# Input by a casting DMA, a last layer norm without its bf16 copy, stores on two queues, four side rows per head

## Chip, cores and metric

One Trainium2 chip, eight of its cores. Each core runs the same program on one of eight sequences of 2048 tokens with 1024 channels; there is no traffic between cores. The time is that of the slowest core, in microseconds.

## What is computed

Two transformer-like layers, each an attention and a feed-forward part, each part followed by a residual sum and a layer norm without gain (cut from the reference):

```python
x = L0_attn_x                                   # (8, 2048, 1024) fp32
x = _layernorm(x + _L0_attn_ref(x, Wq, Wk, Wv, Wo, bo), axis=-1)
x = _layernorm(x + _L0_ffn_ref(x, w_router, W1, b1, W2, b2), axis=-1)
x = _layernorm(x + _L1_attn_ref(x, time_decay, time_first, ...), axis=-1)
x = _layernorm(x + _L1_ffn_ref(x, w_r, b_r, W1, b1, W2, b2), axis=-1)

# _L0_attn_ref: 16 heads of 64, causal, with a linear distance penalty
scores = einsum('bhqd,bhkd->bhqk', q, k) - slopes[:, None, None] * dist
attn = softmax(where(causal, -inf, scores) / sqrt(64)); out = (attn @ v) @ Wo + bo
# _layernorm: (x - mean) / sqrt(var + 1e-5)
```

The two feed-forward parts choose half of the tokens by a router; layer 1's attention is a recurrence over time (WKV).

## The kernel before

x is kept transposed, channels on partitions: eight tiles XR0 to XR7 of 128 x 2048 in fp32 hold the residual stream through the whole program, and eight tiles XB0 to XB7 a bf16 copy for TensorE. One chunk (kc) is one such tile; a block of columns (tt) is 512 tokens.

The program is a list. `Em.op` and `Em.dma` append an instruction for one engine with the semaphore values it waits for; each engine plays its own instructions in the order in which they were appended. `Em.dma` uses a few semaphores in turn per issuing engine: four for SyncE, eight for GpSimd, one for ScalarE. A transfer waits, on the engine that issues it, until the earlier one on the same semaphore has landed. `Em.barrier` makes all engines wait for everything so far; one stands behind each part.

In order:

- `load_stream` (L183): SyncE issues the eight transfers of XR; behind each one's landing VectorE casts the tile into XB (L192).
- `l0_attn`: GpSimd's queue brings half of the weights WV (L368, fp32 in memory, bf16 in SBUF, cast by the transfer); 128 matmuls (L375) make V for 16 groups of 128 tokens, each the sum over the eight XB tiles, and the same again for the other half. Then eight pairs of heads. For each pair come the weights WQB and WKB (L409, L412), and for each head a small side input: the tiles QA and KA hold q and k in rows 0 to 63 and, in rows 64 to 66, three rows whose products add the distance penalty to the scores. QA's rows (augq) are loaded per head by SyncE for the even head and by ScalarE for the odd one (L420), KA's (augk, which is the same for all heads) once ahead of the loop (L425). The matmuls of Q and K (L441) are evacuated by VectorE (L450, L455) into QA and KA; then follow scores (L473), ScalarE's exponential (L482), on the diagonal a mask (L490), and the product with V (L501).
- `layernorm` (L219), called four times with the tags ln0 to ln3, `last=True` for ln3. VectorE casts all of XR to XB (L232). For each block of 512 columns: ScalarE squares each chunk (L243), TensorE sums XB (L248) and the squares (L256) over channels, VectorE and ScalarE make the factors on one partition (L269 to L292), TensorE spreads them (L296, L300), VectorE copies them out (L304, L307). Then eight chunks are multiplied (L313), shifted (L318) and cast into XB (L324), even chunks on VectorE and odd ones on GpSimd. The next block's squares read XR and its sums read XB, tracked by whole tile and not by column.
- `store_stream` (L198): SyncE issues eight stores of XR to yT (L205), each as soon as its tile's last write is done, and waits for all.

Of the kernel before, what the change touches and what calls it, by code (L numbers as in the profile page):

```python
# [10 lines left out]
BF16 = mybir.dt.bfloat16  # L11
# [5 lines left out]
T = 2048  # L17
NC = 8
H = 16
# [4 lines left out]
BF = ml_dtypes.bfloat16  # L24
# [115 lines left out]
class Build:  # L140
# [42 lines left out]
    def load_stream(self, xname):  # L183
        em = self.em
        self.XR = [self.sb(f"XR{kc}", [128, T]) for kc in range(NC)]
        self.XB = [self.sb(f"XB{kc}", [128, T], BF16) for kc in range(NC)]
        xT = self.dram_in(xname, [D, T])
        for kc in range(NC):
            src = xT.rearrange("(c p) t -> c p t", p=128)[kc]
            self.XR[kc].wrote(em.dma(  # L190
                "sync", lambda e, s=src, d=self.XR[kc]: e.dma_start(out=d.ap[:], in_=s)))
            tcb = em.op("vector", lambda e, k=kc: e.tensor_copy(  # L192
                self.XB[k].ap[:], self.XR[k].ap[:]),
                after=self.XR[kc].rdeps() + self.XB[kc].wdeps())
            self.XB[kc].wrote(tcb)
            self.XR[kc].read(tcb)

    def store_stream(self, yname):  # L198
        em = self.em
        yT = self.nc.dram_tensor(yname, [D, T], F32, kind="ExternalOutput").ap()  # L200
        toks = []
        for kc in range(NC):
            dst = yT.rearrange("(c p) t -> c p t", p=128)[kc]
            toks.append(em.dma(
                "sync", lambda e, d=dst, s=self.XR[kc]: e.dma_start(out=d, in_=s.ap[:]),  # L205
                after=self.XR[kc].rdeps()))
        self.em._push("sync", None, toks, None, 0)

# [10 lines left out]
    def layernorm(self, tag, last=False):  # L219
        em = self.em  # L220
# [10 lines left out]
        for kc in range(NC):  # L231
            tcb = em.op("vector", lambda e, k=kc: e.tensor_copy(  # L232
                self.XB[k].ap[:], self.XR[k].ap[:]),
                after=self.XR[kc].rdeps() + self.XB[kc].wdeps())
            self.XB[kc].wrote(tcb)
            self.XR[kc].read(tcb)
        for tt in range(NTT):
            col = tt * 512
            Psum, Psq = PsumL[tt % 2], PsqL[tt % 2]
            Pa, Pb = PaL[tt % 2], PbL[tt % 2]  # L240
            for kc in range(NC):
# [3 lines left out]
                    after=self.XR[kc].rdeps() + sq.wdeps())  # L245
# [4 lines left out]
                    start=(k == 0), stop=(k == NC - 1)),  # L250
# [20 lines left out]
                after=Psum.rdeps() + SR.wdeps())  # L271
# [38 lines left out]
            for kc in range(NC):  # L310
                tmp = TMP[(kc % 2) + 2 * (tt % 2)]
                eng = "vector" if kc % 2 == 0 else "gpsimd"
                u1 = em.op(eng, lambda e, t=tmp, k=kc, c=col: e.tensor_tensor(  # L313
                    t.ap[:], self.XR[k].ap[:, c:c + 512], ABS_.ap[:, 0:512], ALU.mult),
                    after=self.XR[kc].wdeps() + ABS_.rdeps() + tmp.wdeps() + [v1])
                tmp.wrote(u1)
                ABS_.read(u1)
                u2 = em.op(eng, lambda e, t=tmp, k=kc, c=col: e.tensor_tensor(  # L318
                    self.XR[k].ap[:, c:c + 512], t.ap[:], ABS_.ap[:, 512:1024], ALU.add),
                    after=[u1, v2] + ABS_.rdeps())  # L320
                self.XR[kc].wrote(u2)
                tmp.read(u2)
                ABS_.read(u2)
                u3 = em.op(eng, lambda e, k=kc, c=col: e.tensor_copy(  # L324
                    self.XB[k].ap[:, c:c + 512], self.XR[k].ap[:, c:c + 512]),
                    after=[u2] + self.XB[kc].wdeps())
                self.XB[kc].wrote(u3)
                self.XR[kc].read(u3)
        if not last:
            em.barrier()  # L330
        es.close()
# [2 lines left out]
    def l0_attn(self):  # L334
# [3 lines left out]
        wq = self.dram_in("Wqh", [NC, 128, 1024])  # L338
        wk = self.dram_in("Wkh", [NC, 128, 1024])
        m01d = self.dram_in("m01", [128, 4 * 512], BF16)  # L340
        augq = self.dram_in("augq", [H, 3, T], BF16)
        augk = self.dram_in("augk", [3, T], BF16)
        bspd = self.dram_in("biasp", [128, H * 19])

        M01 = self.sb("M01", [128, 4 * 512], BF16, esA)
# [68 lines left out]
            wkb.wrote(tk)  # L414

        def prefetch_bufs(hp, i):
            qa2 = [QA[0], QA[1]]
            h = 2 * hp + i
            qeng = "sync" if i == 0 else "scalar"
            ta = em.dma(qeng, lambda e, hh=h, b=qa2[i]: e.dma_start(  # L420
                out=b.ap[64:67, :], in_=augq[hh]), after=qa2[i].wdeps())
            qa2[i].wrote(ta)

        for i in range(2):
            tb = em.dma("sync", lambda e, b=KA[i]: e.dma_start(  # L425
                out=b.ap[64:67, :], in_=augk), after=KA[i].wdeps())
            KA[i].wrote(tb)

        for hp in range(H // 2):
            qa2 = [QA[0], QA[1]]  # L430
# [29 lines left out]
            for i in range(2):  # L460
                h = 2 * hp + i
                qa, ka = qa2[i], ka2[i]
                for qt in range(NTT):
# [4 lines left out]
                    def emit_S(kt):  # L468
                        psc = Psc[pbi[0] % 3]
                        pb = PB[pbi[0] % 3]  # L470
                        pbi[0] += 1
                        tmm = em.op("tensor", lambda e, P=psc, k=kt, q=qcol,
                                    kb=ka, qb=qa: e.matmul(  # L473
                            P.ap[:], kb.ap[0:67, k * 128:(k + 1) * 128],
                            qb.ap[0:67, q:q + 512], start=True, stop=True),
                            after=ka.rdeps() + qa.rdeps() + psc.wdeps())
                        ka.read(tmm)
                        qa.read(tmm)
                        psc.wrote(tmm)
                        dv = 4 * qt - kt  # L480
                        bcol = h * 19 + (dv + 3)
                        tex = em.op("scalar", lambda e, P=psc, b=pb, bc=bcol: e.activation(  # L482
                            b.ap[:], P.ap[:], AF.Exp, scale=0.125,
                            bias=BSP.ap[:, bc:bc + 1]),
                            after=psc.rdeps() + pb.wdeps() + BSP.rdeps())
                        psc.read(tex)
                        pb.wrote(tex)
                        j = kt - 4 * qt
                        if j >= 0:
                            tmk = em.op("vector", lambda e, b=pb, jj=j: e.tensor_tensor(  # L490
                                b.ap[:], b.ap[:], M01.ap[:, jj * 512:(jj + 1) * 512],
                                ALU.mult), after=pb.wdeps() + M01.rdeps())
                            M01.read(tmk)
                            pb.wrote(tmk)
                        pend.append((kt, pb))
# [754 lines left out]
def host_prep(inputs):  # L1250
# [59 lines left out]

    qloc = np.tile(np.arange(512, dtype=np.float64), NTT)
    kloc = np.tile(np.arange(128, dtype=np.float64), 16)
    augq = np.zeros((H, 3, T), np.float64)
    augk = np.zeros((3, T), np.float64)
    augk[0] = kloc
    augk[1] = 1.0
    augk[2] = 1.0
    biasp = np.zeros((128, H * 19), np.float32)
    for h in range(H):
        s = slopes[h]  # L1320
        vq = -s * qloc
        vqh = vq.astype(BF).astype(np.float64)
        augq[h, 0] = s
        augq[h, 1] = vqh
        augq[h, 2] = vq - vqh
        for dv in range(-3, 16):
            biasp[:, h * 19 + dv + 3] = -s * (128.0 * dv) / 8.0
    d["augq"] = augq.astype(BF)
# [54 lines left out]
```

How the kernel before makes its waits and increments, by code:

```python
            def body(e, _eng=eng_name):  # L103
                for (eng, waits, fn, inc) in self.q:
                    if eng != _eng:
                        continue
                    for (sem, v) in waits:
                        e.wait_ge(sem, v)
                    if fn is None:
                        continue
                    instr = fn(e)
                    if inc is not None:
                        instr.then_inc(*inc)
```

## Time and profile before

| | us |
|---|---|
| median of two timed runs (3519.16, 3554.71) | 3536.93 |
| profiled execution, its time | 3518.43 |
| its span, slowest core | 3516.9 |
| span of the fastest core | 3487.3 |

Busy in that span: TensorE 2238.2 us (64%), VectorE 1256.2 (36%), ScalarE 944.7 (27%), GpSimd 594.4 (17%).

All rows are of the slowest core (core 5) unless they say otherwise. Times in the rows are microseconds from the span's start, except "mean ns". PE is TensorE, PEld its weight load, DVE VectorE, ACT ScalarE, POOL GpSimd, SP SyncE; a q behind an engine's name marks its instruction queue, where DMAs are issued. PEclk is the TensorE clock that was granted, as a share of 2.4 GHz (0.5 is 1.2 GHz); DMA the mean busy share of the core's 16 DMA engines; GB/s what they wrote. Brackets behind an instruction hold the idle time ahead of it and what ended it.

### The profile page before, as it was taken

What the parts mean: (1) busy time and instruction counts of PE and PEld (TensorE: products, weight loads), DVE (VectorE), ACT (ScalarE), POOL (GpSimd) and SP (SyncE); (2) the same over time, 40 slices, a digit from 0 to 9 for tenths busy, and PEclk for the clock granted to TensorE, in tenths of its full rate; (3) what the DMA queues carried; (4) which work ended last, traced back from release to release, by engine and by line L of the source; (5) the groups of instructions that cost most, each with busy time, mean ns of one, the idle gap of its engine ahead of it and who ended that gap; (6) DMA issues with size and microseconds to landing.
All of it is one profiled execution on the core that took longest, in us unless ns stands there. A gap on an engine that the chain in (4) does not pass through costs nothing.

```text
span 3516.9 us, 28665 instructions; the slowest of 8 cores (3487.3 to 3516.9 us)
## 1 busy us (share of the span) xinstructions
PE 2238.2 (64%) x7902; PEld 825.1 (23%) x7902; DVE 1256.2 (36%) x1913; ACT 944.7 (27%) x1370; POOL 594.4 (17%) x584
## 2 busy tenths in 40 slices
PE   4767666766676347696958424566543869696942
PEld 1222222222222012232423101222201323242310
DVE  2333333333333733101010478876564310101146
ACT  0246444644460211020201112434421102020111
POOL 0000000000000420000000256654333000000025
PEclk9877787777778568898989656788856889798965
DMA  4000000000001035898989315111102589898832
GB/s 128 13 4 4 7 7 4 4 7 7 1 1 25 0 60 97 142 173 142 164 146 163 62 15 102 30 48 33 50 11 54 105 140 175 138 166 149 156 69 96
DMA packets 47027, 254.52 MB, mean 72 GB/s; under 512 B 4519, under 2 KB 13032, under 8 KB 19358
## 3 DMA queue, kind: packets, MB, share of 16 engines
q0 software_dynamic: 31104, 218.15, 36.4%
q1 hardware_dynamic: 15726, 34.44, 2.9%
q8 instruction: 74, 1.21, 0.1%
q14 instruction: 75, 0.61, 0.1%
q10 hardware_dynamic: 48, 0.10, 0.0%
HBM read 462.37 MB, written 12.60 MB: 135 GB/s over the span
## 4 chain that ended last, share of the span: by engine, by line
PE 41%; DMA 19%; DVE 18%; issue 8%; ACT 7%; POOL 5%; DVEq 0%; ACTq 0%; POOLq 0%; SPq 0%
PE P L801 10%; PE P L824 6%; DMA W2B<-W2g 5%; PE P L473 5%; DMA X2B<-W2g 5%; PE P L501 4%; PE P L441 4%; DMA W1B<-W1g 4%; ACT PBt L482 4%; DMA X1B<-W1g 3%; PE P L842 3%; PE P L1119 2%; PE P L577 2%; PE P L375 2%; DVE PBt L490 1%
## 5 line engine op out<-in xcount | busy, mean ns | idle before, releaser
L482 ACT ACTIVATE PBt<-P,BSP 128x512 bf16<-128x512 f32 x640 | 407.2, 691 | 412.0 <-PE P L473 407.6
L809 ACT ACTIVATE HB<-P,CP 128x512 bf16<-128x512 f32 x256 | 175.9, 687 | 1004.2 <-PE P L801 994.3
L501 PE MATMUL P<-PBt,VT 128*65 128x512 bf16 x640 | 315.2, 496 | 93.0 <-DVE PBt L490 77.5
L473 PE MATMUL P<-QA,KA 67*128 67x512 bf16 x640 | 304.8, 511 | 8.1 <-DVE KA L450 8.0
L801 PE MATMUL P<-XB,W1B 128*128 128x512 bf16 x1024 | 255.6, 396 | 42.0 <-DMA W1B<-W1g 40.8
L801 PE MATMUL P<-XB,X1B 128*128 128x512 bf16 x1024 | 255.7, 396 | 35.9 <-DMA X1B<-W1g 35.8
L490 DVE TENSOR_TENSOR PBt<-PBt,M 128x512 bf16<-128x512 bf16 x256 | 108.6, 425 | 331.8 <-ACT PBt L482 331.6
L765 DVE SCALAR_TENSOR_TENSOR F0T<-P,CP,GBF 128x512 f32<-128x512 f32 x32 | 23.9, 746 | 533.4 <-PE P L824 325.4
L1209 DVE SCALAR_TENSOR_TENSOR F1T<-P,CP,XR 128x512 f32<-128x512 f32 x32 | 23.9, 747 | 511.5 <-PE P L824 317.2
L842 PE MATMUL P<-HB,X2B 128*128 128x512 bf16 x384 | 130.3, 508 | 107.8 <-DMA X2B<-W2g 97.5
L842 PE MATMUL P<-HB,W2B 128*128 128x512 bf16 x384 | 125.6, 494 | 110.8 <-DMA W2B<-W2g 108.4
L1031 PE MATMUL P<-XB,KTA 128*128 128x512 bf16 x256 | 77.0, 451 | 157.9 <-ACT EKb L1038 103.6
L248 PE MATMUL P<-XB,OC 128*1 128x512 bf16 x128 | 72.1, 563 | 164.4 <-DVE XB L324 97.7
L824 PE MATMUL P<-HB,X2B 128*128 128x512 bf16 x640 | 163.0, 388 | 4.3 <-DMA X2B<-W2g 4.1
L824 PE MATMUL P<-HB,W2B 128*128 128x512 bf16 x640 | 162.2, 387 | 1.5 <-DMA W2B<-W2g 1.4
L501 PEld LDWEIGHTS P<-PBt,VT 128*65 128x65 bf16 x640 | 83.5, 130 | 326.0 <-issue 325.7
L801 PEld LDWEIGHTS P<-XB,W1B 128*128 128x128 bf16 x1024 | 102.4, 101 | 181.0 <-issue 74.9
L801 PEld LDWEIGHTS P<-XB,X1B 128*128 128x128 bf16 x1024 | 102.8, 102 | 173.3 <-issue 66.2
L409 POOL DMA_DIRECT2D WQB<-Wqh x8 | 4.2, 528 | 681.0 <-PE P L441 638.8
L441 PE MATMUL P<-XB,WQB 128*128 128x512 bf16 x256 | 84.3, 489 | 50.6 <-DVE QA L455 44.4
L1119 PE MATMUL P<-RWK,OTB 128*128 128x512 bf16 x256 | 67.4, 429 | 49.8 <-DMA OTB<-ot_bf 25.4
L441 PE MATMUL P<-XB,WKB 128*128 128x512 bf16 x256 | 60.4, 378 | 58.2 <-DVE KA L455 43.5
(259 smaller groups left out, 3043.1 us busy)
## 6 DMA issues: line engine op xcount, KB each, us to landing
W2B<-W2g POOLq DMA_DIRECT2D x64, 1024.0 KB, 10.3
X2B<-W2g POOLq DMA_DIRECT2D x64, 1024.0 KB, 10.2
W1B<-W1g POOLq DMA_DIRECT2D x32, 1024.0 KB, 13.8
X1B<-W1g POOLq DMA_DIRECT2D x32, 1024.0 KB, 13.0
XR<-xT SPq DMA_DIRECT2D x8, 1024.0 KB
RTA<-rt_bf SPq DMA_DIRECT2D x32, 256.0 KB
OTB<-ot_bf SPq DMA_DIRECT2D x8, 1024.0 KB
yT<-XR SPq DMA_DIRECT2D x8, 1024.0 KB
```

Source lines behind the costliest of these rows:

```text
L248: tm = em.op("tensor", lambda e, k=kc, c=col: e.matmul(Psum.ap[0:1, :], self.OC.ap[:], self.XB[k].ap[:, c:c + 512], start=(k == 0), stop=( ...
L441: mm = em.op("tensor", lambda e, k=kc, w=wbuf, P=Ps, c=col: e.matmul(P.ap[:], w.ap[:, k * 128:(k + 1) * 128], self.XB[k].ap[:, c:c + 512], ...
L473: kb=ka, qb=qa: e.matmul(P.ap[:], kb.ap[0:67, k * 128:(k + 1) * 128], qb.ap[0:67, q:q + 512], start=True, stop=True),
L482: tex = em.op("scalar", lambda e, P=psc, b=pb, bc=bcol: e.activation(b.ap[:], P.ap[:], AF.Exp, scale=0.125, bias=BSP.ap[:, bc:bc + 1]), af ...
L490: tmk = em.op("vector", lambda e, b=pb, jj=j: e.tensor_tensor(b.ap[:], b.ap[:], M01.ap[:, jj * 512:(jj + 1) * 512], ALU.mult), after=pb.wd ...
L501: f=first, l=last: e.matmul(P.ap[0:65, :], VT.ap[:, (k * H + hh) * 65:(k * H + hh) * 65 + 65], b.ap[:], start=f, stop=l),
L801: mm = em.op("tensor", lambda e, k=kc, q=hq, P=Ph, b=w1b, c=col: e.matmul(P.ap[:], b.ap[:, q * 1024 + k * 128: q * 1024 + k * 128 + 128], ...
L809: ev = em.op("scalar", lambda e, P=Ph, h=hc: e.activation(HBc[h].ap, P.ap[:], act, bias=self.CP.ap[:, b1_off + h:b1_off + h + 1], scale=1. ...
L824: mm = em.op("tensor", lambda e, q=hq, o=oc, b=w2b, h=hc, Pp=P: e.matmul(Pp.ap[:], b.ap[:, q * 1024 + o * 128: q * 1024 + o * 128 + 128], ...
L842: mm = em.op("tensor", lambda e, q=hq, o=oc, b=w2b, h=hc, Pp=P: e.matmul(Pp.ap[:], b.ap[:, q * 1024 + o * 128: q * 1024 + o * 128 + 128], ...
L1031: mm = em.op("tensor", lambda e, k=kc, w=wb, P=Pp, xi=xin, o=off: e.matmul(P.ap[:], w.ap[:, o + k * 128: o + k * 128 + 128], xi[k].ap[:], ...
L1119: mm = em.op("tensor", lambda e, c=cc, o=oi, Pp=Po, r=rwk: e.matmul(Pp.ap[:], OTB.ap[:, c * 512 + o * 128: c * 512 + o * 128 + 128], r.ap[ ...
```

## The change

Four edits:

1. XB is no longer cast from XR by VectorE. GpSimd issues eight transfers of its own from the same fp32 input, which cast on the way.
2. In ln3 the cast L324 is left out, on both engines. XB isn't read after it.
3. The stores alternate: even tiles on SyncE, odd ones on ScalarE.
4. The side rows of QA and KA are four in place of three, and KA's are now per head: they hold the slope times the key's position as a bf16 value and its remainder, where before augk held the bare position and augq the slope. KA's rows are loaded per head behind QA's, on the same engine; the two transfers ahead of the loop go.

```diff
@@ load_stream
             self.XR[kc].wrote(em.dma(
                 "sync", lambda e, s=src, d=self.XR[kc]: e.dma_start(out=d.ap[:], in_=s)))
-            tcb = em.op("vector", lambda e, k=kc: e.tensor_copy(
-                self.XB[k].ap[:], self.XR[k].ap[:]),
-                after=self.XR[kc].rdeps() + self.XB[kc].wdeps())
-            self.XB[kc].wrote(tcb)
-            self.XR[kc].read(tcb)
+            self.XB[kc].wrote(em.dma(
+                "gpsimd", lambda e, s=src, d=self.XB[kc]: e.dma_start(out=d.ap[:], in_=s)))
@@ store_stream
             toks.append(em.dma(
-                "sync", lambda e, d=dst, s=self.XR[kc]: e.dma_start(out=d, in_=s.ap[:]),
+                "sync" if kc % 2 == 0 else "scalar",
+                lambda e, d=dst, s=self.XR[kc]: e.dma_start(out=d, in_=s.ap[:]),
                 after=self.XR[kc].rdeps()))
@@ layernorm
-                u3 = em.op(eng, lambda e, k=kc, c=col: e.tensor_copy(
-                    self.XB[k].ap[:, c:c + 512], self.XR[k].ap[:, c:c + 512]),
-                    after=[u2] + self.XB[kc].wdeps())
-                self.XB[kc].wrote(u3)
-                self.XR[kc].read(u3)
+                if not last:
+                    u3 = em.op(eng, lambda e, k=kc, c=col: e.tensor_copy(
+                        self.XB[k].ap[:, c:c + 512], self.XR[k].ap[:, c:c + 512]),
+                        after=[u2] + self.XB[kc].wdeps())
+                    self.XB[kc].wrote(u3)
+                    self.XR[kc].read(u3)
@@ l0_attn, prefetch_bufs
             ta = em.dma(qeng, lambda e, hh=h, b=qa2[i]: e.dma_start(
-                out=b.ap[64:67, :], in_=augq[hh]), after=qa2[i].wdeps())
+                out=b.ap[64:68, :], in_=augq[hh]), after=qa2[i].wdeps())
             qa2[i].wrote(ta)
-
-        for i in range(2):
-            tb = em.dma("sync", lambda e, b=KA[i]: e.dma_start(
-                out=b.ap[64:67, :], in_=augk), after=KA[i].wdeps())
-            KA[i].wrote(tb)
+            tb = em.dma(qeng, lambda e, hh=h, b=ka2[i]: e.dma_start(
+                out=b.ap[64:68, :], in_=augk[hh]), after=ka2[i].wdeps())
+            ka2[i].wrote(tb)
@@ l0_attn, emit_S
-                            P.ap[:], kb.ap[0:67, k * 128:(k + 1) * 128],
-                            qb.ap[0:67, q:q + 512], start=True, stop=True),
+                            P.ap[:], kb.ap[0:68, k * 128:(k + 1) * 128],
+                            qb.ap[0:68, q:q + 512], start=True, stop=True),
```

GpSimd's queue at the start of the program, before (xT is the input, Wvh the V weights; S_dqg0 to S_dqg7 are GpSimd's eight DMA semaphores, lines are those of each kernel's own file):

```order
L115 UNCONDITIONAL_BRANCH
L368 DMA WVbf<-Wvh 128x4096 x2
L409 DMA WQB<-Wqh 128x1024
L412 DMA WKB<-Wkh 128x1024
L409 DMA WQB<-Wqh 128x1024
```

and after the change:

```order
L115 UNCONDITIONAL_BRANCH
L193 DMA XB<-xT 128x2048 x8
L367 DMA WVbf<-Wvh 128x4096 x2
L408 DMA WQB<-Wqh 128x1024
L411 DMA WKB<-Wkh 128x1024
L408 DMA WQB<-Wqh 128x1024
```

Eight transfers of XB have come in ahead of the first one of WV; the cast L192 is gone from VectorE.

ScalarE's queue around the first two pairs of heads, before (augq and augk are the side rows in memory; S_dqc0 is ScalarE's one DMA semaphore; L534 and L537 end a head):

```order
L420 DMA QA<-augq 3x2048 [waits S_vector,S_tensor,S_dqs0,S_dqs1,S_dqs2,S_dqs3,S_dqg0,S_dqg1]
L482 ACTIVATE PBt<-P,BSP 128x512 [waits S_tensor] x3
...
L534 ACTIVATE DENR<-DENR 1x2048 [waits S_vector]
L537 ACTIVATE RBR<-DENR 1x2048 [waits S_scalar]
L420 DMA QA<-augq 3x2048 [waits S_dqc0]
L482 ACTIVATE PBt<-P,BSP 128x512 [waits S_tensor] x3
```

and after:

```order
L422 DMA KA<-augk 4x2048 [waits S_dqc0]
L479 ACTIVATE PBt<-P,BSP 128x512 [waits S_tensor] x3
...
L531 ACTIVATE DENR<-DENR 1x2048 [waits S_vector]
L534 ACTIVATE RBR<-DENR 1x2048 [waits S_scalar]
L419 DMA QA<-augq 4x2048 [waits S_dqc0]
L422 DMA KA<-augk 4x2048 [waits S_dqc0]
L479 ACTIVATE PBt<-P,BSP 128x512 [waits S_tensor] x3
```

A transfer into KA has come in between the one into QA and the first exponential of the pair, and waits for the one into QA.

GpSimd's last instructions, before (ln3tmp is a scratch tile of the last layer norm):

```order
L313 TENSOR_TENSOR ln3tmp<-XR,ln3abs 128x512 [waits S_scalar]
L318 TENSOR_TENSOR XR<-ln3tmp,ln3abs 128x512 [waits S_gpsimd]
L324 CAST XB<-XR 128x512 [waits S_gpsimd,S_tensor]
L313 TENSOR_TENSOR ln3tmp<-XR,ln3abs 128x512 [waits S_scalar]
L318 TENSOR_TENSOR XR<-ln3tmp,ln3abs 128x512 [waits S_gpsimd]
L324 CAST XB<-XR 128x512 [waits S_gpsimd,S_tensor]
```

and after:

```order
L311 TENSOR_TENSOR ln3tmp<-XR,ln3abs 128x512 [waits S_gpsimd,S_scalar]
L316 TENSOR_TENSOR XR<-ln3tmp,ln3abs 128x512 [waits S_gpsimd]
L311 TENSOR_TENSOR ln3tmp<-XR,ln3abs 128x512 [waits S_gpsimd,S_scalar]
L316 TENSOR_TENSOR XR<-ln3tmp,ln3abs 128x512 [waits S_gpsimd]
L311 TENSOR_TENSOR ln3tmp<-XR,ln3abs 128x512 [waits S_gpsimd,S_scalar]
```

The casts are gone and the multiply and the add follow each other.

## Rows read from the trace of the kernel before

**Rows 1.** The page's part 4: the chain of waits, share of the span by line

```profile
PE P L801 10%; PE P L824 6%; DMA W2B<-W2g 5%; PE P L473 5%; DMA X2B<-W2g 5%; PE P L501 4%; PE P L441 4%; DMA W1B<-W1g 4%; ACT PBt L482 4%; DMA X1B<-W1g 3%; PE P L842 3%; PE P L1119 2%; PE P L577 2%; PE P L375 2%; DVE PBt L490 1%
```

**Rows 2.** Spans and mean granted clock of two of the cores

```profile
core 4: 3487.7 us, clock 0.786
core 5: 3516.9 us, clock 0.778
```

**Rows 3.** Chain of waits in order of time, 0 to 400 us: start, length, what

```profile
1.06 2.09 DMA CP<-cpack
...
25.56 12.29 DMA XR<-xT
37.94 1.24 DVE XB L192
39.32 28.27 PE P L375 x121
68.13 10.22 DMA WVbf<-Wvh
```

**Rows 4.** Busy time by stretch: start:end, length, engines' busy us, PEclk, DMA share, GB/s

```profile
3.00:17.00 14.00, 0.00 (x0) 0.00 (x0) 0.21 (x1) 0.00 (x0) 0.00 (x0) 1.00 0.98 194
17.00:38.00 21.00, 4.09 (x7) 0.72 (x7) 8.44 (x8) 0.00 (x0) 0.00 (x0) 1.00 0.99 342
...
68.00:79.00 11.00, 0.42 (x2) 0.17 (x3) 0.69 (x1) 0.00 (x0) 0.53 (x1) 0.62 0.58 96
```

**Rows 5.** Timeline of VectorE and GpSimd in ln3's fourth block: start, length, instruction

```profile
3490.45 0.69 DVE L313 TENSOR_TENSOR ln3tmp<-XR,ln3abs 128x512 f32<-128x512 f32 x1
3490.49 1.77 POOL L313 TENSOR_TENSOR ln3tmp<-XR,ln3abs 128x512 f32<-128x512 f32 x1 [10.02 <-DVE ln3abs L307]
3491.24 1.56 DVE L318 TENSOR_TENSOR XR<-ln3tmp,ln3abs 128x512 f32<-128x512 f32 x1
3492.40 1.52 POOL L318 TENSOR_TENSOR XR<-ln3tmp,ln3abs 128x512 f32<-128x512 f32 x1
3492.91 1.30 DVE L324 CAST XB<-XR 128x512 bf16<-128x512 f32 x1
...
3505.26 1.26 POOL L318 TENSOR_TENSOR XR<-ln3tmp,ln3abs 128x512 f32<-128x512 f32 x1
```

**Rows 6.** Timeline of ln3's third block, its start and its end

```profile
3463.62 1.77 POOL L313 TENSOR_TENSOR ln3tmp<-XR,ln3abs 128x512 f32<-128x512 f32 x1 [10.02 <-DVE ln3abs L307]
...
3478.41 1.26 POOL L318 TENSOR_TENSOR XR<-ln3tmp,ln3abs 128x512 f32<-128x512 f32 x1
...
3479.87 0.63 ACT L243 ACTIVATE ln3sq<-XR 128x512 bf16<-128x512 f32 x1 [1.90 <-PE P L256]
...
3481.00 0.63 PE L256 MATMUL P<-ln3sq,OC 128*1 128x512 bf16 x1
...
3482.10 0.68 DVE L273 TENSOR_SCALAR ln3sr<-P 1x512 f32<-1x512 f32 x1
```

**Rows 7.** Busy time by stretch at the end of the program

```profile
3490.00:3494.00 4.00, 0.00 (x0) 0.00 (x0) 3.69 (x4) 0.00 (x0) 3.30 (x2) 0.50 0.08 35
3494.00:3496.00 2.00, 0.00 (x0) 0.00 (x0) 1.79 (x4) 0.00 (x0) 1.88 (x2) 0.50 1.05 434
...
3512.00:3514.00 2.00, 0.00 (x0) 0.00 (x0) 0.00 (x0) 0.00 (x0) 0.00 (x0) 0.50 0.83 344
3514.00:3516.00 2.00, 0.00 (x0) 0.00 (x0) 0.00 (x0) 0.00 (x0) 0.00 (x0) 0.50 0.00 0
```

**Rows 8.** The two transfers into WV: time from issue to landing

```profile
DMA to landing us min/median/max: 10.2/12.6/15.0
```

**Rows 9.** Timeline of attention's second pair: ScalarE's issue, first evacuations of Q and K

```profile
227.82 0.25 ACTq L420 DMA_DIRECT2D QA<-augq  x1
...
236.46 0.68 DVE L450 CAST QA<-P 64x512 bf16<-64x512 f32 x1 [2.72 <-PE P L441]
...
252.84 0.68 DVE L450 CAST KA<-P 64x512 bf16<-64x512 f32 x1 [2.25 <-PE P L441]
```

More of the change, by code:

```diff
@@ L340, in l0_attn @@
         m01d = self.dram_in("m01", [128, 4 * 512], BF16)
-        augq = self.dram_in("augq", [H, 3, T], BF16)
-        augk = self.dram_in("augk", [3, T], BF16)
+        augq = self.dram_in("augq", [H, 4, T], BF16)
+        augk = self.dram_in("augk", [H, 4, T], BF16)
         bspd = self.dram_in("biasp", [128, H * 19])
@@ L416, in prefetch_bufs @@
         def prefetch_bufs(hp, i):
-            qa2 = [QA[0], QA[1]]
+            qa2, ka2 = [QA[0], QA[1]], [KA[0], KA[1]]
             h = 2 * hp + i
@@ L1312, in host_prep @@
     kloc = np.tile(np.arange(128, dtype=np.float64), 16)
[L1313 to L1317, printed above, removed]
+    augq = np.zeros((H, 4, T), np.float64)
+    augk = np.zeros((H, 4, T), np.float64)
     biasp = np.zeros((128, H * 19), np.float32)
@@ L1322, in host_prep @@
         vqh = vq.astype(BF).astype(np.float64)
-        augq[h, 0] = s
-        augq[h, 1] = vqh
-        augq[h, 2] = vq - vqh
+        augq[h, 0] = 1.0
+        augq[h, 1] = 1.0
+        augq[h, 2] = vqh
+        augq[h, 3] = vq - vqh
+        vk = s * kloc
+        vkh = vk.astype(BF).astype(np.float64)
+        augk[h, 0] = vkh
+        augk[h, 1] = vk - vkh
+        augk[h, 2] = 1.0
+        augk[h, 3] = 1.0
         for dv in range(-3, 16):
```

## Prediction

> **What bounds the kernel now.** I read the spans of the cores first, then the chain of waits by line, then the chain in order of time at the two ends of the program, because the diff touches only the loading of x, the last layer norm, the storing of y, and a small side input of attention. The chain by line [rows 1] is long and mixed: FFN matmuls (L801, L824), their weight transfers (W2B, X2B), attention matmuls and exponentials. Nothing of that is touched, and every block ends in a barrier, so a time won or lost at an end of the program is handed on whole: it doesn't vanish in slack further on. The slowest core takes 3516.9 us [rows 2], its execution 3518.4 us.
>
> At the start the chain is a chain of transfers: XR, fp32, 1 MB a tile, lands last at 37.85, a VectorE cast (L192) of 1.24 us follows, and at 39.32 TensorE is off with 121 of the first 128 matmuls of V (L375) in 28.27 us [rows 3]. The other 7 have run one by one as casts came. What ends this stretch is the sixteen DMA engines: their busy share is 0.98 from 3 to 17 us and 0.99 from 17 to 38 us [rows 4].
>
> At the end the chain goes through the last layer norm's four blocks of 512 columns. In each, GpSimd has four odd chunks (multiply L313, add L318, cast L324), VectorE four even ones, and the statistics of the next block wait for the last of them. A block is 26.87 us long (GpSimd's first L313 starts at 3463.62 and at 3490.49) [rows 5, 6]. Behind the fourth block the stores of y: DMA share 1.05 at 3494 to 3496, still 0.83 at 3512 to 3514, then nothing, with the span's end at 3516.9 [rows 7]. So the last block ends by transfers and not by GpSimd, whose last add ends at 3506.52.
>
> **Start: XB by a casting DMA.** Removed: eight casts, of which the path has only the last, 1.24 us and some 0.1 of hand-over. Added: eight transfers on GpSimd's queue, each of which reads the 1 MB of a tile again and writes half a MB, and they stand ahead of the first WV transfer. The first matmul needs WV, so it now needs everything that queue has had before. VectorE had hidden its casts between landings at no cost to the DMA engines; the new transfers take DMA time, which is what runs out. In units of all 16 engines busy:
> XR, 8.39 MB at 342 GB/s [rows 4]: 24.5 us.
> WV: alone, the transfer issued at 68.13 keeps the engines busy 0.58 of 11 us = 6.4 us [rows 4] for 1.05 MB written and 2.1 MB read, so about 328 GB/s of source.
> XB, 8.39 MB of source at that rate: 25.6 us.
> M01 and BSP, 0.68 MB behind XR: 2.0 us.
> Together 58.5 us. The same sum for before (3.2 us until CP has landed, 24.5, 6.4) gives 34.1, and XR had landed at 37.85; the 3.7 us missing are in the first stretch, which wrote only 194 GB/s: 2.72 MB, of which 1.05 WV, so 3.77 MB of source in 14 us, 269 GB/s. After: 3.2 + 58.5 + 3.7 = 65.4 if all of this must be done before WV has landed. M01 and BSP need not be (they may fall behind WV if XR gets less than its half), so I take 64 for the start of the matmuls. In place of 39.32 that is 24.7 us late, and 7 more matmuls at 28.27/121 = 0.23 us are 1.6: **+26.3 us**. Bounds: with XR and small ones partly behind WV, a start at 58, +20; with the mixed rate of 269 GB/s for all 19.6 MB of source, 73 us, a start at 77, +39. Nothing later absorbs it: the second WV transfer (68.13) waits for the first half's matmuls and moves along.
>
> How two queues share the engines no row resolves. By the Trainium skill (DMA: Bandwidth & Descriptors, Queues, rings and completion order) each DMA engine goes round-robin between queues, packet by packet; by that XR and XB would finish near each other and WV last, at about the 65 above, and the low bound, where XB goes first, falls away. The first WV transfer landing after 15.0 us against 10.2 for the second [rows 3, 8] fits a shared engine but doesn't show the rule.
>
> **Last layer norm without L324.** The casts of ln3 feed nobody. How much of them is time? The rows of the fourth block fit one reading: GpSimd and VectorE never progress together. VectorE's add issued at 3491.24 ends at 3492.80, 0.54 behind the end of GpSimd's multiply (3492.26); GpSimd's add, issued at 3492.40, ends at 3493.92, 1.12 behind VectorE's; VectorE's cast ends at 3494.21, 0.29 behind GpSimd's [rows 5]. So a GpSimd two-input operation costs 1.12 us and a VectorE one 0.54 of a shared turn. Without casts the turns alternate: 8 x (1.12 + 0.54) = 13.3, with 0.1 for the first, 13.4 us from VectorE's start at 3490.45. Before it was 3506.52 - 3490.45 = 16.1. Gain 2.7 a block.
> Behind the block: before, the add's end (3479.67) was followed by the second statistics reading L273 at 3482.10, 2.43 later, since GpSimd's cast and both sums stood between. Now only the square (3479.87, 0.63 us) and its sum (L256, 0.63) stand there: 0.20 + 0.63 + 0.14 + 0.63 + 0.1 = 1.70. Gain 0.7 [rows 6].
> 3.4 us in each of three blocks: **-10.2 us**. The fourth gains GpSimd's end but not XR0's, from where the stores run, so nothing there. Bounds: -20 if the engines no longer hinder each other (8 x (1.12 + 0.14) = 10.1 a block, -6.0 - 0.7 times 3); -3 if the removed cast is refilled by waiting.
>
> The Trainium skill (SBUF — State Buffer, SBUF: two separate sides) has the port pair of VectorE and GpSimd as an exclusive lock held for a whole instruction, with two-input VectorE operations among those that take it. By that the waiting stays, and -10.2 holds and not -20. Rows 5 agree (0.54, 1.12, 0.29 behind the other's end each time).
>
> **Stores on two queues.** 8.39 MB at a share near 1.0 take the 20 us from 3493.7 to 3513.6 whichever queue issues them. But SyncE has four semaphores and ScalarE one, so ScalarE's four stores go strictly one behind the other. Let a hand-over cost about 2.1 us, the time of the small CP transfer [rows 3]. A store alone needs 2.5 us, shared 5. XR1 is issued 1.1 us behind XR0 and lands at 6.1, XR3 runs from 8.1 to 13.1, SyncE's four are done at 15.0, XR5 runs 15.1 to 17.6, XR7 19.6 to 22.1: 2.1 us over the 20. With hand-overs of 3 us it is 25.1. Value **+3**, bounds 0 (the share leaves no gain) and +6.3 (three bare hand-overs).
>
> The Trainium skill (DMA: Bandwidth & Descriptors, Issuing engines are not separate DMA queues) says that issuing on several engines saves sequencer time only. By that the term would be 0; the 1.05 to 0.83 share of rows 7 agrees that there is no bandwidth to win.
>
> **augk per head.** Contraction over 68 rows and not 67 changes no matmul's 512 columns. Each head pair adds two 16 KB transfers. ScalarE's second one waits for the first, some 2.1 us, in a stretch where its next work is an exponential: the issue was at 227.82, the first K evacuation is at 252.84 and the exponentials come after all of K [rows 9]. Cover over 20 us. VectorE's K evacuations now wait for that transfer, issued 25 us ahead. Cost 0; if the cover were gone, 8 x 2.1 = +17. A gain is excluded, since nothing leaves the path.
>
> **Sum.** +26.3 - 10.2 + 3 + 0 = +19.1: 3518.4 + 19.1 = 3537.5 for an execution like the profiled one. Of before's two timed runs one (3519.2) agrees with the profiled one and one is 1% above; their median is 18.5 us over the profiled one. I lean to the lower and say 3541.
>
> **Rivals.**
> Cheap start: XB needn't wait behind XR, so it lands early, the matmuls start at 58 (+20), the layer norm is freed (-20), stores cost 0: 3518, no slower than before. For it: the 26.3 rests on XR having its full share. Against: WV is last in its queue, and rows 5 show the blocking among two-input operations too.
> Dear start: both streams at 269 GB/s all the time, start at 77 (+39), stores +6, layer norm -10: +35, 3553. For it: the first 14 us with a casting transfer in the mix. Against: all eight cores in their first transfers there.
> Clock: the shift of every stage by 15 to 25 us changes how long TensorE is granted 2.4 GHz. Price: cores 4 and 5 differ by 0.008 of mean clock and 29 us [rows 2], so 0.02 less, to 0.758, costs some 70: 3518 + 19 + 70 = 3607, slower by over 2%. Against: nothing in the middle of the program changes order. Decides from 0.758 on.
> augk wait exposed: +17 on the sum, 3555. Against: rows 9.
>
> **Chances.** Forecast 0.62 (own range 3522 to 3562), cheap start 0.15, dear start 0.15, clock 0.03, augk 0.05. A measurement of this kernel tells about 2% (70 us) from no change: only the clock case passes that; faster by that much takes an unseen gain, 0.01. Same 0.96, slower 0.03. The range, 3514 to 3582, takes in cheap and dear start and the 1% between runs.
>
> **What would show it.** First full run of V matmuls at 58 to 70 in place of 39.3, engines' share near 1 until then, V matmuls waiting for WV and not for XB. ln3's blocks 23.5 us apart in place of 26.9, with GpSimd's adds still ending 1.1 us behind VectorE's. DMA share below 1 in the last 5 us. Clock 0.778 to 0.786. Wrong if matmuls start before 50, if the blocks are 20 us apart, or if K evacuations wait for a DMA.

## The result and the profile after

| | before | after |
|---|---|---|
| median, same comparison (33 and 34 runs), us | 3518.5 | 3526.7 |
| ratio, 95% interval | 1 | 1.0024 [1.0017, 1.0032] |
| profiled execution, its time | 3518.4 | 3529.8 |
| its span, slowest core | 3516.9 (core 5) | 3528.2 (core 1) |
| mean of the eight spans | 3500.6 | 3511.7 |

The change costs 0.24%, some 8.4 us. The forecast's sum was +19.1 us on an execution like the profiled one, 3537.5, and leaned to 3541: right that it is slower and right that it is within 2%, but the sum is more than twice too dear. The ratio leaves disturbed executions out, the medians don't.

To find 11 us among 3500, the slowest core is the wrong place to look: the eight spans of one profile differ by 30 us. I cut all eight cores' timelines at the first instruction of each stage and took the mean of the eight lengths (us):

| stage | before | after | difference |
|---|---|---|---|
| start to first Q matmul | 113.7 | 141.1 | +27.4 |
| eight head pairs | 959.4 | 950.9 | -8.4 |
| output projection | 70.0 | 70.6 | +0.6 |
| ln0, ln1, ln2 together | 357.8 | 356.6 | -1.2 |
| both feed-forward parts | 1412.2 | 1415.7 | +3.5 |
| layer 1's attention | 460.3 | 459.9 | -0.4 |
| ln3, first square to first store | 103.4 | 93.3 | -10.1 |
| first store to end | 24.0 | 23.6 | -0.4 |

Two of the differences are large and were forecast (+26.3 and -10.2). The third, -8.4 in the head pairs, was not: that part stood at 0. The +3.5 in the feed-forward parts, whose instructions are untouched, is the size by which they wander: the second one has a mean of 703.0 us in the profile of before, and 701.2 to 710.4 in the kernels below, with the same instructions there.

**The start.** The chain in order of time of the slowest core, start, length, what:

```profile
0.00 64.06 another core or an unknown queue
64.06 0.14 issue
64.19 30.65 PE P L374 x128
...
95.43 10.16 DMA WVbf<-Wvh
```

and its busy time by stretch (columns as in [rows 4]):

```profile
3.00:17.00 14.00, 0.00 (x0) 0.00 (x0) 0.00 (x0) 0.00 (x0) 3.50 (x7) 1.00 1.00 220
17.00:38.00 21.00, 0.00 (x0) 0.00 (x0) 0.00 (x0) 0.00 (x0) 0.00 (x0) 1.00 1.02 253
38.00:55.00 17.00, 0.00 (x0) 0.00 (x0) 0.00 (x0) 0.00 (x0) 0.00 (x0) 1.00 1.02 250
55.00:60.00 5.00, 0.00 (x0) 0.00 (x0) 0.00 (x0) 0.00 (x0) 0.00 (x0) 1.00 1.05 202
60.00:65.00 5.00, 0.81 (x3) 0.35 (x3) 0.00 (x0) 0.00 (x0) 0.00 (x0) 1.00 0.57 129
```

Against [rows 3] the V matmuls start at 64.19 and not at 39.32, all 128 in one run. The engines' share stays at 1.00 or more from 3 to 60 us, yet from 17 us on GB/s is some 250 and not the 342 of [rows 4]: the tiles that a casting transfer writes in bf16 have half the bytes of their fp32 source, and GB/s counts what is written. The profile has no name for what it waits for; the chain puts it to an unknown queue, while the list of waits has "PE P L374 <- DMA WVbf<-Wvh" with 64.2 us as the longest. A wait that starts at 0 tells only what landed last.

How the two queues share the engines was open in the prediction. The first 35.8 us of the same core, by queue (q0 is GpSimd's, q1 SyncE's; packets, MB written, share of 16 engines):

```profile
q0 software_dynamic: 706, 2.62, 49.5%
q1 hardware_dynamic: 846, 5.28, 44.9%
```

They split the engines about evenly. 2.62 MB is half of the 5.24 that GpSimd's queue has to write before the matmuls, so XB doesn't go first, and the low bound of the prediction, a start at 58, didn't come.

**The last layer norm.** Timeline of VectorE and GpSimd of the slowest core, third block and the start of the fourth, as in [rows 5, 6]:

```profile
3478.84 1.77 POOL L311 TENSOR_TENSOR ln3tmp<-XR,ln3abs 128x512 f32<-128x512 f32 x1 [10.15 <-DVE ln3abs L305]
...
3480.76 1.52 POOL L316 TENSOR_TENSOR XR<-ln3tmp,ln3abs 128x512 f32<-128x512 f32 x1
...
3481.27 1.57 DVE L311 TENSOR_TENSOR ln3tmp<-XR,ln3abs 128x512 f32<-128x512 f32 x1
...
3482.49 1.47 POOL L311 TENSOR_TENSOR ln3tmp<-XR,ln3abs 128x512 f32<-128x512 f32 x1 [0.20 <-POOL XR L316]
...
3482.94 1.57 DVE L316 TENSOR_TENSOR XR<-ln3tmp,ln3abs 128x512 f32<-128x512 f32 x1
...
3502.47 1.77 POOL L311 TENSOR_TENSOR ln3tmp<-XR,ln3abs 128x512 f32<-128x512 f32 x1 [10.15 <-DVE ln3abs L305]
```

The blocks are 3502.47 - 3478.84 = 23.63 us apart, in place of 26.87. Each of these VectorE operations takes 1.57 us, where one that nothing held up took 0.69 [rows 5]: GpSimd's add ends at 3482.28, VectorE's multiply at 3482.84, 0.56 later; GpSimd's next multiply at 3483.96, 1.12 after that. They take turns of 0.56 and 1.12, as worked out from [rows 5].

**The end.** The stores of the slowest core (SPq and ACTq are the queues that issue) and the last stretches:

```profile
3504.87 10.33 SPq L203 DMA_DIRECT2D yT<-XR  x4
...
3505.98 18.20 ACTq L203 DMA_DIRECT2D yT<-XR  x4
```

```profile
3522.00:3524.00 2.00, 0.00 (x0) 0.00 (x0) 0.00 (x0) 0.00 (x0) 0.00 (x0) 0.50 0.57 238
3524.00:3526.00 2.00, 0.00 (x0) 0.00 (x0) 0.00 (x0) 0.00 (x0) 0.00 (x0) 0.50 0.74 307
3526.00:3528.00 2.00, 0.00 (x0) 0.00 (x0) 0.00 (x0) 0.00 (x0) 0.00 (x0) 0.50 0.53 217
```

ScalarE's four stores go one behind the other, the issue of its last ending 18.2 us after its first began, and the engines' share in the last 6 us is 0.53 to 0.74, as forecast. But data moves until just ahead of the span's end at 3528.2, where in [rows 7] nothing moved from 3514 on and the span ended at 3516.9. Before, something else than the stores ended the program.

**The head pairs.** The waits of TensorE that end with an evacuation of Q or K: total us, times, longest. Before (core 5):

```profile
PE P L441 <- DVE QA L455: 59.1, 32, 2.2
PE P L441 <- DVE KA L455: 43.5, 24, 1.8
```

after (core 1):

```profile
PE P L438 <- DVE QA L452: 55.3, 32, 1.7
PE P L438 <- DVE KA L452: 41.5, 24, 1.7
```

The same 56 hand-overs, 5.8 us less. The timeline shows it as a constant 0.1 us. Before (core 5):

```profile
119.64 0.69 DVE L455 CAST QA<-P 64x512 bf16<-64x512 f32 x1
120.58 1.89 PE L441 MATMUL P<-XB,WQB 128*128 128x512 bf16 x8 [1.83 <-DVE QA L455]
```

and after (core 5 too):

```profile
155.30 0.69 DVE L452 CAST QA<-P 64x512 bf16<-64x512 f32 x1
156.14 1.89 PE L438 MATMUL P<-XB,WQB 128*128 128x512 bf16 x8 [1.73 <-DVE QA L452]
```

From the cast's end to the matmul's start: 120.58 - 120.33 = 0.25 us before, 156.14 - 155.99 = 0.15 after. The engines and shapes are the same. What differs is the order of two waits. `_push` collects a wait per semaphore in a dict, in the order in which tokens first come, and the matmul's list is WQB, XB, then the PSUM tile. While VectorE cast XB, XB's token was VectorE's, so `S_vector` entered the dict first. With XB brought by a DMA it isn't there, and the PSUM tile's own list gives TensorE's semaphore first. So edit 1 changed these instructions too, of which the diff shows nothing. The rows of TensorE's order (56 of the 64 groups have the two waits in this order, 8 of them with a weight's DMA ahead; the first group of a pair has none on VectorE), before

```
L441 MATMUL P<-XB,WQB 128x512 [waits S_vector,S_tensor]
```

and after

```
L438 MATMUL P<-XB,WQB 128x512 [waits S_tensor,S_vector]
```

`play` issues the waits in the order of the list. TensorE's wait on itself has long been met, but before it stands behind the late one, so it comes only when that one has passed. That this is what costs the 0.1 us is a theory so far.

### The profile page after: what moved, and what is told of

It reads as the page before. It is cut to its first block, busy times and chain, and to the rows that moved or that the text cites. A ratio compares the mean times of both kernels' runs of the same rounds, so it can differ in the third digit from the quotient of the medians.

```text
span 3528.2 us, 28653 instructions; the slowest of 8 cores (3491.4 to 3528.2 us)
## 1 busy us (share of the span) xinstructions
PE 2227.0 (63%) x7902; PEld 820.1 (23%) x7902; DVE 1236.4 (35%) x1889; ACT 942.8 (27%) x1370; POOL 585.4 (17%) x576
## 4 chain that ended last, share of the span: by engine, by line
PE 40%; DMA 19%; DVE 16%; issue 8%; ACT 7%; POOL 7%; another core or an unknown queue 2%; DVEq 0%; ACTq 0%; POOLq 0%; SPq 0%
PE P L798 9%; PE P L821 5%; DMA W1B<-W1g 5%; PE P L470 4%; DMA W2B<-W2g 4%; PE P L498 4%; DMA X1B<-W1g 4%; PE P L438 4%; ACT PBt L479 4%; DMA X2B<-W2g 4%; PE P L839 4%; POOL XR L316 2%; PE P L1116 2%; PE P L374 2%
## 5 line engine op out<-in xcount | busy, mean ns | idle before, releaser
L470 PE MATMUL P<-QA,KA 68*128 68x512 bf16 x640 | 301.5, 507 | 8.1 <-DVE KA L447 8.0
L762 DVE SCALAR_TENSOR_TENSOR F0T<-P,CP,GBF 128x512 f32<-128x512 f32 x32 | 23.9, 747 | 534.3 <-PE P L821 325.9
L1206 DVE SCALAR_TENSOR_TENSOR F1T<-P,CP,XR 128x512 f32<-128x512 f32 x32 | 23.9, 747 | 515.0 <-PE P L821 319.1
L374 PE MATMUL P<-WVbf,XB 128*128 128x512 bf16 x256 | 60.8, 404 | 75.4 <-DMA WVbf<-Wvh 75.4
```

What stands on the lines that cost most here:

```text
L374: mt = em.op("tensor", lambda e, k=kc, ti=tile, P=Pv: e.matmul(P.ap[:], self.XB[k].ap[:, ti * 128:(ti + 1) * 128], WV.ap[:, k * 512:(k + 1 ...
L470: kb=ka, qb=qa: e.matmul(P.ap[:], kb.ap[0:68, k * 128:(k + 1) * 128], qb.ap[0:68, q:q + 512], start=True, stop=True),
```

## The experiments

Theory for the head pairs: **the order of waits**. Rivals: the DMA start itself (augk per head, other data times) or the clock. Each run is compared with the kernel before on the same chip. In the stage tables "head pairs" is the mean of eight cores in the profiled execution.

**The order undone in the changed kernel, and done in the one before.**

```diff
@@ x1_order_back: the changed kernel, L438
-                                   (Ps.wdeps() if kc == 0 else [])))
+                                   ((Ps.r + [Ps.w]) if kc == 0 else [])))
@@ x2_order_only: the kernel before, L441
-                            after=(wbuf.rdeps() + self.XB[kc].rdeps() +
-                                   (Ps.wdeps() if kc == 0 else [])))
+                            after=(wbuf.rdeps() + (Ps.wdeps() if kc == 0 else []) +
+                                   self.XB[kc].rdeps()))
```

> The changed kernel with one thing undone: at the projections of Q and K (L438) TensorE waits first for VectorE's semaphore and then for its own, as before, where the change had turned the two round. Wait-order theory (a wait that is passed last of two costs about 0.1 us if the late one stands first): the hand-over from L452 to the next L438 goes from 0.15 back to 0.25 us (idle 1.73 to 1.83), the stretch from the first Q matmul to the first output projection, mean of the cores, from 950.9 back to about 959, the kernel 6 to 8 us slower than the changed one. Rival, the granted clock has been luckier in the changed kernel because attention starts 27 us later: hand-overs 1.73, stretch at 951, no change of time. Rival, augk per head or 68 rows make it faster: the same, no change.

> The kernel before with only the order of those two waits turned (its own semaphore first). Wait-order theory: idle ahead of L441 1.73 in place of 1.83 us, attention's stretch 951 in place of 959.4, the kernel 6 to 8 us faster than before, ratio about 0.998. Both rivals: no change.

| | median, us | ratio to before | head pairs | Q and K waits |
|---|---|---|---|---|
| x1_order_back | 3531.6 | 1.0042 [1.0008, 1.0076] | 957.7 | 58.7 + 44.0 |
| x2_order_only | 3528.7 | 1.0003 [0.9967, 1.0038] | 952.5 | 55.7 + 41.0 |

The stage goes with the order of the waits and not with the way in which XB is loaded: 957.7 with the changed kernel's data and the old order, 952.5 with the old data and the new order. The totals tell nothing at this size: x2's interval is 0.7% wide for the 0.2% in question, and x1's eight spans have a mean of 3511.8, that of the changed kernel (3511.7), since the feed-forward parts happened to be 5 us shorter in that execution. The stage and the waits do tell. Over all profiles with one order or the other, those further down included, the stage is 957.7 to 963.3 with the old order (before, x1, x3, x5, x6) and 950.0 to 956.6 with the new one (the changed kernel, x2, x4, x7, x8), and the time from the cast's end to the matmul's start, mean of all hand-overs, is 0.25 us in each of the first and 0.15 in each of the second.

**Edit 1 undone, and edit 1 alone.** x3_dve_cast_back is the changed kernel with VectorE's cast back in `load_stream`; x4_load_only is the kernel before with that one edit:

```diff
@@ x4_load_only, load_stream
-            tcb = em.op("vector", lambda e, k=kc: e.tensor_copy(
...
+            self.XB[kc].wrote(em.dma(
+                "gpsimd", lambda e, s=src, d=self.XB[kc]: e.dma_start(out=d.ap[:], in_=s)))
```

> The changed kernel with the input loaded as before (VectorE casts); ln3 without casts, stores on two queues and augk per head stay. The start falls by the 27 us that it cost: V matmuls off at 39.3. Wait-order theory: XB's VectorE token is back ahead in the list, so the hand-over is 1.83 again and attention's stretch 959; net against before -10 (ln3) and 0 to +3 (stores): ratio 0.997 to 0.998. Rivals (augk, 68 rows): attention stays at 951 and the ratio is 0.9945.

> The kernel before with only the input edit. V matmuls off at 64, attention's start 27 us later. Wait-order theory: hand-over 1.73, stretch 951, so net +27 - 8 = +19, ratio 1.0054. Rivals that put attention's gain on augk or the 68 rows: stretch 959, net +27, ratio 1.0077. Rival that puts it on the later start: stretch 951, ratio 1.0054, so this run tells only augk from the other two.

| | median ratio to before | to first Q matmul | head pairs | ln3 | store stage |
|---|---|---|---|---|---|
| x3_dve_cast_back | 0.9979 [0.9938, 1.0019] | +1.2 | 963.3 | 94.0 | 23.7 |
| x4_load_only | 1.0056 [1.0028, 1.0084] | +27.4 | 954.2 | 103.4 | 22.3 |

x4 carries the whole loss: 1.0056 is +19.7 us, that is +27.4 at the start and less by the head pairs' and the store stage's gains. In it the waits have their new order (55.3 + 41.0) without augk's edit; x3 has augk's edit without the order, and 963.3. So augk per head brings no gain. 963.3 is 4 above before at the same idle (59.0 + 44.0): two cores of it took 978, one of them at a mean clock of 0.767, where the other six took 955 to 961. The stage has a noise of some us that the waits' sum doesn't have.

**The other two edits alone.** x5_store_only is the kernel before with even stores on SyncE, odd on ScalarE; x6_ln3_only is the kernel before without L324 in ln3.

> The kernel before with the stores alternating between SyncE and ScalarE, nothing else. From the first store's issue to the end of the span it was 24.0 us before and 23.3 in the changed kernel. Theory A (the end of the kernel before is set by GpSimd's final drain, 9.94 us behind its last cast, and not by the stores, whose data are through 2.9 us earlier): stores may take up to 2 us more and the stage stays at 24.0 on most cores; data end 1.4 us later than before. Theory B (the two queues are what took 0.7 us away): 23.3.

> The kernel before without the casts of ln3, one store queue. Blocks of ln3 23.6 us apart in place of 26.87, the stretch from the first square to the first store 103.4 to 93.3. Theory A: GpSimd's last operation comes 3.4 us earlier against the first store, so the drain no longer ends last and the store stage falls from 24.0 to about 21.7 (20.8 of data and 0.7 behind them). In all -12 us against before, ratio 0.9965. Theory B: store stage 24.0, -10. Attention's stretch stays at 959 (the wait order is that of before).

| | ratio to before | ln3 | first store to end |
|---|---|---|---|
| x5_store_only | 0.9991 [0.9959, 1.0023] | 103.4 | 24.0 on all eight cores |
| x6_ln3_only | 0.9968 [0.9926, 1.0010] | 93.9 | 21.9 |

ln3 gains 9.5 alone. The store stage is more odd: one queue 24.0 (before), two queues 24.0 (x5), exactly, on every core; with one queue and no cast it is 21.9 (21.7 on six of eight cores), with one queue and XB loaded by GpSimd 22.3 (21.7 on six of eight cores). A length that is the same to 0.1 us on eight cores and with either issue isn't that of transfers. SyncE's last wait shows it. Before:

```profile
SPq L1232 <- PEq L1232: 2.5, 1, 2.5
```

and in x4_load_only:

```profile
SPq L1229 <- PEq L1229: 0.2, 1, 0.2
```

SyncE has its stores done and stands 2.5 us in the final meeting of the engines. The engine that comes last there is GpSimd: its closing drain, an instruction that the trace records at that line and that isn't counted as busy, starts 10.17 us ahead of the span's end in before and takes 9.94 us, the same in x2 and x5. It takes 1.77 in x4 and 2.70 in after, x1, x7 and x8: with XB loaded by GpSimd it is some 8 us shorter, and the records don't tell why. In x3 and x6 it takes 10.87, but in x6 it starts 12.2 us ahead of the end on six cores, since the last cast is gone, and the stores end last. (The record of the drain begins with GpSimd's last operation, a cast of 0.61 us or an add of 1.52; that is the 0.9 between 9.94 and 10.87, and between 1.77 and 2.70.)

With the drain out of the way the stage is 21.7 with one queue, and 23.3 with two (six of after's eight cores; 24.5 and 24.8 on two): +1.6. x5 has the two queues' cost under the drain. Its slowest core, whose first store is issued at 3496.6:

```profile
3517.60:3518.60 1.00, 0.00 (x0) 0.00 (x0) 0.00 (x0) 0.00 (x0) 0.00 (x0) 0.50 0.99 401
3518.60:3519.60 1.00, 0.00 (x0) 0.00 (x0) 0.00 (x0) 0.00 (x0) 0.00 (x0) 0.50 0.30 123
```

Its data ends 22.5 us behind the first store's issue, on every core, and before's 21.0 to 21.1: 1.4 us that the drain hides.

**A version that is faster: XR behind WV.** The price of edit 1 is that 8.4 MB of XR share the engines with what V needs. XR is needed only by the residual sum, some 960 us behind the first Q matmul. x7_xr_behind_wv issues its loads behind the landing of the first WV transfer; x8_best also puts all stores back on SyncE.

```diff
@@ x7_xr_behind_wv: the changed kernel, load_stream
-            self.XR[kc].wrote(em.dma(
-                "sync", lambda e, s=src, d=self.XR[kc]: e.dma_start(out=d.ap[:], in_=s)))
@@ l0_attn, behind the transfer into WV (tw is its token)
+            if half == 0:
+                xT = self.din["xT"].rearrange("(c p) t -> c p t", p=128)
+                for kc in range(NC):
+                    self.XR[kc].wrote(em.dma(
+                        "sync", lambda e, s=xT[kc], d=self.XR[kc]: e.dma_start(
+                            out=d.ap[:], in_=s), after=[tw]))
```

> The changed kernel with XR's eight loads issued behind the landing of the first WV transfer; M01 and BSP stay early. Theory of the 27 us (the DMA engines have twice the bytes to move ahead of WV, at a rate of 330 to 345 GB/s of source): XB 25.6 + WV 6.4 + M01 and BSP 2.0 + 3.2 + about 1 to 3.7, V matmuls off at 38 to 42 in place of 64, and XR's 24.5 us lie beside the first half's 28 us of matmuls, the second WV transfer is not late: ratio against before 0.9955 to 0.997. Rival (transfers that cast are slow by themselves, or GpSimd's queue starts them late): V matmuls off at 50 or later.

> The same as x7_xr_behind_wv with all stores on SyncE again. Start as there, ln3 93.3, attention 951, store stage 21.7 in place of 23.3 to 24.8: 1.6 to 3 us better than x7_xr_behind_wv, some 20 us better than before, ratio 0.9945. If the two store queues cost nothing, the same as x7_xr_behind_wv.

Chain of x7's slowest core from the start:

```profile
1.55 8.62 DMA XB<-xT
...
10.71 28.05 DMA WVbf<-Wvh
...
38.89 12.46 PE P L378 x49
```

and by stretch:

```profile
3.00:17.00 14.00, 0.00 (x0) 0.00 (x0) 0.00 (x0) 0.00 (x0) 3.51 (x7) 1.00 0.99 178
17.00:38.00 21.00, 0.00 (x0) 0.00 (x0) 0.00 (x0) 0.00 (x0) 0.00 (x0) 1.00 0.98 163
38.00:45.00 7.00, 6.11 (x21) 2.58 (x22) 1.37 (x2) 0.00 (x0) 0.00 (x0) 1.00 0.75 275
45.00:66.00 21.00, 20.86 (x85) 8.94 (x86) 7.14 (x12) 0.00 (x0) 0.00 (x0) 0.87 0.98 308
```

The matmuls start at 38.89 with all 128 ahead of them, XR fills the engines beside them from 45 us on (0.98 at 308 GB/s), and the 25 us are back at that point. At the first Q matmul (117.2 us, mean) 23.9 of the 27.4 are. x7: 3505.0 us, ratio 0.9945 [0.9908, 0.9981], faster than both kernels. x8: 3512.8, 0.9978 [0.9933, 1.0024]. It was expected at 21.7 in the store stage and at 0.9945. The first didn't come, the second its interval neither shows nor excludes: the stage is 21.7 on two cores and 23.3 to 23.8 on six (mean 23.1, against x7's 24.2), so one queue isn't always at 21.7 and the 1.6 is the difference of the shortest cores; and its head pairs had two cores at 970. Whether x8 differs from x7 stays open.

**The wait amplified, and the order set everywhere.** In x9_four_more_waits the first matmul of each Q and K group, in the kernel before, waits four times more, behind its other waits, for VectorE's semaphore to be 1, which it has been since the start. In x10_own_first (the kernel before) and x11_best_own_first (x7) an engine's wait on its own semaphore is put first on every instruction.

```diff
@@ x9_four_more_waits, Em._push and L441
+        for _ in range(extra):
+            waits.append((self.sems["vector"], 1))
...
+                            extra=(4 if kc == 0 else 0))
@@ x10_own_first and x11_best_own_first, Em._push
-        for s, v in seen.items():
+        for s, v in sorted(seen.items(), key=lambda kv: kv[0] != eng):
```

> The kernel before, with four extra waits on VectorE's semaphore for the value 1 (true long ago) behind the others at the first matmul of each Q and K projection group. Theory A (each wait that stands behind the late one costs TensorE about 0.1 us): the idle time ahead of these matmuls goes from 1.83 to about 2.2 us (mean), 64 of them make 64 x 0.4 = 26 us, the stage of the head pairs goes from 959 to about 985 us, ratio about 1.007. Theory B (the gain of the changed kernel in that stage was the clock or the data's timing, and a satisfied wait is free): idle 1.83, stage 959, ratio 1.000.

> The kernel before, with the waits of every instruction sorted so that an engine's wait on its own semaphore stands first, in all stages. Theory A: the 64 projection groups give back their 0.1 us each, stage of the head pairs 952 us or less (other handovers there can give some more), ratio 0.998 or lower. Theory B (the order of waits is nothing): stage 959 and ratio 1.000.

> The changed kernel with XR's loads issued behind WV's landing (as in x7_xr_behind_wv), and own-engine waits sorted first everywhere. Theory A: V matmuls at 39, stage of the head pairs 950 or a little less, 0.1 to 0.3% under x7_xr_behind_wv, so 0.992 to 0.994 of the kernel before. Theory B: the same as x7_xr_behind_wv, 0.9945.

| | median, us | ratio to before | head pairs | Q and K waits, sum |
|---|---|---|---|---|
| before (median on the same chip, stage and waits of its profile above) | 3519.0 | | 959.4 | 59.1 + 43.5 |
| x9 | 3608.3 | 1.0258 [1.0244, 1.0271] | 1047.5 | 73.0 + 54.3 |
| x10 | 3501.2 | 0.9954 [0.9931, 0.9977] | 945.9 | 53.7 + 39.9 |
| x11 | 3507.0 | 0.9950 [0.9923, 0.9977] | 942.7 | 53.7 + 40.4 |

x9 misses both theories, on the dear side: 26 us were expected and 88 came. Timeline (core 5):

```profile
115.63 3.57 PE L443 MATMUL P<-XB,WQB 128*128 128x512 bf16 x8 [6.77 <-DMA WQB<-Wqh]
...
121.49 3.56 PE L443 MATMUL P<-XB,WQB 128*128 128x512 bf16 x8 [2.29 <-DVE QA L458]
```

The idle time is 2.29, that is 0.46 more for four waits (0.11 each): that part is Theory A's, 64 x 0.45 = 29 us. But the eight matmuls take 3.56 us in place of 1.89. Leaving out the first group of each pair, which is slow in both, on the six cores with all records 296 of 336 groups take less than 2.0 us in before and 7 of 336 in x9, where the median is 3.29. The busy time by stretch says why. x9 (core 7):

```profile
120.00:126.00 6.00, 3.67 (x9) 1.18 (x10) 1.38 (x2) 0.00 (x0) 0.00 (x0) 0.50 0.00 0
```

before (core 5):

```profile
120.00:126.00 6.00, 3.58 (x16) 1.43 (x16) 1.71 (x3) 0.00 (x0) 0.00 (x0) 1.00 0.00 0
```

The granted clock is 0.50 (1.2 GHz) where it was 1.00, and in the same 6 us 9 matmuls are done in place of 16. TensorE had been idle 2.26 to 2.29 us ahead of each group, where before it was 1.83, and through most of these groups it doesn't have the 2.4 GHz. The busy time of all Q and K matmuls, mean of the cores (with missing records made up for), goes from 145.1 to 205.8 us, +60.7; with the 29 of idle that is 90 against the 88 measured. The other stages are unchanged within 2.6 us. So 0.1 us at a hand-over isn't always worth 0.1 us: here 0.46 us more of idle ahead of each group went with the lower clock. No run lengthens the gap by anything else than waits.

x10 gives the gain of the order without anything else of the change: Q and K waits 93.6 in place of 102.6, head pairs -13.5, total 0.9954. It is more than the 7 from L441 alone. In x10 384 of the exponentials (L482) and 48 of the evacuations (L450) get the same turn, and TensorE's results wait less for them (idle ahead of L482 392.9 us for 407.6); no run turns these alone. It isn't free everywhere: each of the four layer norms is 0.4 us longer (ln0 116.7 for 116.4, ln3 103.8 for 103.4). x11 has both: head pairs 942.7, and the mean of the eight spans is 3472.0, against 3486.6 in x7 and 3500.6 before; half of the 14.6 under x7 is the head pairs, the other half the feed-forward parts, which wander. The 0.992 to 0.994 that were expected of it didn't show. By the ratios (0.9945, 0.9954 and 0.9950) x7, x10 and x11 can't be told apart; all three are faster than both kernels.

## Why the forecast was wrong

The step that failed is that nothing between the two ends of the program changes: "Nothing of that is touched", "nothing in the middle of the program changes order", "A gain is excluded". It put the head pairs at 0, and they measured -8.4 us: edit 1 turned the order of two waits there. The second is the term of the stores, +3 for -0.4. One by one:

- **Start, +26.3: right.** Measured +27.4 at the first Q matmul, matmuls at 64.2 for the 64 taken. The unit (source bytes through sixteen busy DMA engines) held.
- **ln3, -10.2: right.** Measured -10.1, -9.5 alone. By the Trainium skill (SBUF — State Buffer, SBUF: two separate sides) a VectorE operation with two inputs in SBUF and a GpSimd one that reads SBUF lock each other out for a whole instruction; the trace agrees in the rows above (1.57 against 0.69 alone).
- **Stores, +3: wrong.** Measured -0.4. What failed is "8.39 MB at a share near 1.0 take the 20 us from 3493.7 to 3513.6 whichever queue issues them", taken as the end of the program. [Rows 7] themselves show 0.00 from 3514 and a span that goes on for 2.9 us; the prediction has no term for them. They were GpSimd's drain. The cost of two queues is +1.6 on the shortest cores once the drain is out of the way (2.1 to 5.1 had been worked out), the drain's going gives 21.7 - 24.0 = -2.3.
- **augk, 0, "A gain is excluded, since nothing leaves the path": the exclusion failed.** For the edit itself 0 is right (x3 against before). But the head pairs gained 8.4, by edit 1 and not by edit 4: the order of two waits on the first matmul of 56 groups. The idle part is 5.8 us over the 56 hand-overs that the list of waits names. TensorE's busy time in these matmuls is also 2.7 less (142.4 for 145.1), which x2 (144.8) and x4 (144.6) don't repeat, so that part isn't shown to come from the order and its cause stays open.
- **The sum.** +26.3 - 10.2 + 3 + 0 = +19.1 against a mean of +11.1 in the profiles, which are +27.4 - 10.1 - 0.4 - 8.4 and +2.6 of the rest, and +8.4 by the ratio. With -6 for the order of waits and 0 for the stores the same sum would have been +10.
- The lean from 3537.5 to 3541, from a median of two runs of which one was 1% above, was wrong by itself: over 33 runs before's median is 3518.5, that of the profiled execution.
- The clock rival did not come in this change (0.781 to before's 0.778), though x9 shows that the granted clock can cost 60 us in this one stage.
- "Cheap start" named 3518, nearer to 3526.7 than the forecast, by luck: neither the start at 58 nor a free layer norm came.

## What to carry to other kernels

When an edit changes who writes a tile, look at the waits of every reader, not only at the lines of the diff: here a recorder that gathers semaphores in a dict turned two waits round on 56 groups, worth 6 to 8 us beside the edit's 27. Put the wait that is expected last behind those that are long met. And before pricing the last stage by its transfers, ask what the last 3 us of the span are when no data moves.

## What was not expected of the hardware

- A semaphore wait that is met long ago costs about 0.1 us when it stands behind the late one (0.25 for 0.15 us from cast to matmul; four more: 2.29 for 1.83 us idle). Whether it costs anything ahead of the late one no run shows.
- GpSimd's closing drain, its last operation included, took 9.94 us in the kernel before and 2.70 in the changed one, 1.77 with edit 1 alone and 10.87 with all edits but edit 1. With eight more transfers on its queue at the start it is shorter; why is open.
- TensorE's clock: with gaps of 1.83 us ahead of each group of eight matmuls the median group took 1.89 us (granted clock 1.00 in 120 to 126 us), with gaps of 2.26 to 2.29 us 3.29, and 3.56 where the clock was 0.50 throughout. 29 us of idle went with 60 more in busy time.
- A casting transfer from fp32 costs the DMA engines by its source: share 1.02 at 253 GB/s written with both kinds in flight and 0.98 at 163 with casting ones nearly alone (x7), where plain fp32 had 0.99 at 342 [rows 4].
